# First routed row tile turned ahead of the last quarter of the shared expert's downward product

## What was changed

The first routed tile of each batch is turned inside the shared expert's second downward product, ahead of its last quarter, once the owners of the tiles are known (`m_owner`) and the tile has been gathered. The second tile is turned behind the first routed up product. The wait for `s_ac` ahead of the first turn is gone; a wait for `s_sc` stands ahead of the first turn through bank 4 instead.

```diff
@@ shared_down(b, g)
                 for j in range(TG):
+                    if g == NG - 1 and j == TG - 1:
+                        pe.wait_ge(q["m_owner"], b + 1)
+                        rows_turned(b, 0)
                     for c in range(FC):
                         last = product(bank_of(4)[:, j * P:(j + 1) * P], gu[:, c, j * P:(j + 1) * P], w2s[:, c, :],
                                        c == 0, c == FC - 1)
@@ products_turned(b, j)
                 n = RT * b + j
+                if j == 0:
+                    pe.wait_ge(q["s_sc"], NG * (b + 1))
                 pe.wait_ge(q["r_gu"], n + 1)
@@ routed(b)
-                pe.wait_ge(q["m_owner"], b + 1)
                 if b == 0:
                     pe.wait_ge(q["l_we"], 48)
-                pe.wait_ge(q["s_ac"], NG * (b + 1))
-                for j in range(2):
-                    rows_turned(b, j)
                 own = {}
                 for j in range(RT + 2):
                     if j < RT:
                         own[j] = expert_of(j)
                         rows_up(b, j, own[j])
+                    if j == 0:
+                        rows_turned(b, 1)
                     if j >= 2:
                         rows_down(b, j - 2, own.pop(j - 2))
                     if j + 2 < RT:
```

## The computation

```python
logits = flat @ gate_W.T
probs = softmax(logits); top_v, top_i = top_k(probs, 2)
gates = zeros((T, 8)).at[rows, top_i].set(top_v)
g = silu(einsum('td,edf->etf', flat, w1_e)); u = einsum('td,edf->etf', flat, w3_e)
out_e = einsum('etf,efd->etd', g * u, w2_e)
routed = einsum('te,etd->td', gates, out_e)
gs = silu(einsum('bsd,ndf->nbsf', h, w1_s)); us = einsum('bsd,ndf->nbsf', h, w3_s)
shared = einsum('nbsf,nfd->bsd', gs * us, w2_s) / 8
x = x + gb * (0.5 * shared + 0.5 * routed)
```

## The kernel as it stood

| | before |
|---|---|
| median of 3 runs | 478.26 us |
| the profiled execution's own time | 477.42 us |
| its span in the profile | 475.4 us |
| mean granted TensorE clock | 0.92 |
| TensorE busy (matmul) | 384.1 us, 81% |
| VectorE busy | 300.7 us, 63% |
| ScalarE busy | 272.5 us, 57% |
| GpSimd busy | 117.3 us, 25% |

### Profiler output for the unedited kernel

The page is one execution under the profiler, slowest core; times in us unless marked ns, Lnnn a source line. Parts: engine busy times, 40 slices in busy tenths (PEclk is TensorE's granted clock), DMA queues, the critical chain, the costliest instruction groups (busy, mean ns, idle before and its releaser), DMA issues. The chain is left out here.

```text
span 475.4 us, 7446 instructions
## 1 busy us (share of the span) xinstructions
PE 384.1 (81%) x2270; PEld 251.8 (53%) x2270; DVE 300.7 (63%) x846; ACT 272.5 (57%) x492; POOL 117.3 (25%) x164
## 2 busy tenths in 40 slices
PE   1689898888885776877799999849768889999970
PEld 1557444444444664455455555537654546667750
DVE  1854889999999466592767777754756722453224
ACT  2145488888888385632778888735853224555430
POOL 5530110000000000004355543230000235656330
PEclk9999999999998697698999999995967979999995
DMA  7980000000000001001011111000010311122104
GB/s 169 322 263 0 2 0 3 0 1 1 2 0 1 2 0 40 7 1 34 22 34 34 34 34 30 17 24 0 1 44 1 103 25 39 52 61 57 29 23 138
DMA packets 21863, 19.61 MB, mean 41 GB/s; under 512 B 6125, under 2 KB 17125, under 8 KB 21829
## 3 DMA queue, kind: packets, MB, share of 16 engines
q1 hardware_dynamic: 16432, 11.88, 8.5%
q0 software_dynamic: 3216, 6.21, 5.5%
q10 hardware_dynamic: 2180, 1.09, 0.8%
HBM read 14.06 MB, written 5.11 MB: 40 GB/s over the span
## 5 line engine op out<-in xcount | busy, mean ns | idle before, releaser
L402 POOL DMA_INDIRECT et<-rows_scratch,rows_from x46 | 45.6, 992 | 189.8 <-DVE rows_to L1066 141.3
L1183 PE MATMUL pb<-w,et 128*128 x184 | 90.6, 616 | 1.2 <-ACT et L627 1.2
L518 ACT ACTIVATE early<-s_all,kguess 128x1024 bf16<-128x1024 f32 x56 | 64.6, 1153 | 20.7 <-DVE kguess L825 11.9
L1111 DVE TENSOR_TENSOR el<-silu,pb 128x512 f32<-128x512 f32 x46 | 31.3, 681 | 67.4 <-ACT silu L635 67.4
L1183 PEld LDWEIGHTS pb<-w,el 128*128 128x128 f32 x368 | 47.0, 194 | 39.9 <-issue 39.9
L1183 PE MATMUL pb<-qk,qs 128*128 128x512 f32 x128 | 59.5, 600 | 3.1 <-ACT el L485 2.1
L1183 PE MATMUL pb<-w,el 128*128 x368 | 51.7, 284 | 12.4 <-ACT el L640 8.1
L409 POOL DMA_INDIRECT y_scratch<-et,rows_to x46 | 45.1, 982 | 52.9 <-DVE et L1119 46.8
L1283 PE MATMUL pb<-ident,el 128*128 128x128 f32 x256 | 39.5, 305 | 16.7 <-DVE el L943 11.5
L1283 PEld LDWEIGHTS pb<-ident,el 128*128 128x128 f32 x256 | 32.7, 157 | 30.9 <-issue 15.6
L1183 PEld LDWEIGHTS pb<-w,et 128*128 128x128 f32 x184 | 32.0, 194 | 27.1 <-issue 25.7
(11 more groups left out here) (236 smaller groups left out, 647.7 us busy)
## 6 DMA issues: line engine op xcount, KB each, us to landing
w<-in_L_ffn_w_e_dram SPq DMA_DIRECT2D x2, 2048.0 KB, 12.5
x_sb<-y_scratch SPq DMA_DIRECT2D x16, 128.0 KB, 2.3
rows_scratch<-x_sb SPq DMA_DIRECT2D x4, 256.0 KB, 2.3
out_dram<-x SPq DMA_DIRECT2D x8, 128.0 KB, 1.9
et<-rows_scratch,rows_from POOLq DMA_INDIRECT x46, 2.7
y_scratch<-et,rows_to POOLq DMA_INDIRECT x46, 2.3
x_sb<-in_L_attn_x_dram ACTq DMA_DIRECT2D x1, 512.0 KB, 5.9
x_sb<-in_L_attn_x_dram SPq DMA_DIRECT2D x1, 512.0 KB, 6.7
```

Source lines behind the costliest of these rows:

```text
L402: pool.indirect_dma_start(out=rows_in[:, n % 4, :], out_offset=None, in_=rows_d[b], in_offset=bass.IndirectOffsetOnAxis(ap=rows_from[:, b, ...
L518: act.activation(under[:, t % 2, :] if r == 3 and t < NT else ajunk, s_all[:, t, :], ACT.Sign, scale=-1.0, bias=col(kguess, t * 4 + r), ac ...
L1111: dve.tensor_tensor(gu_r[:, n % 2, :], silu[:, j % 3, :], bank_of(2 + n % 2), ALU.mult).then_inc(q["r_gu"], 1)
L1183: return pe.matmul(out, lhsT, rhs, start=start, stop=stop)
```

## On the chip

Faster: a run takes 1.4% less time than it did.

The changed kernel took 470.91 us, the median of 6 runs (469.89 to 472.26), beside 478.13 us of the kernel before on the same chips (6 runs, 476.81 to 479.14). The ratio is 0.986 with a 95% interval of 0.9841 to 0.988: faster by 6.7 us (5.7 to 7.6).

What follows compares the result with a forecast made beforehand. The prediction took TensorE's hand-over wait before each batch's first routed up product as the bound. Gains of 3.6 us for both batches plus 0.8 us for the clock made 4.4 us: 478.26 - 4.4 = 473.9 us, range 471.8 to 476.6.

Steps and rivals of the forecast that it cites:

- net 1.8 us per batch: Hand-over before the first routed up product: 2.4 us gained less 0.6 us for the second tile, 3.6 us reaching the end.
- 2.4 us gained per batch at the first up product: Hand-over after the shared expert's last downward product: removing the wait, first turn and copy starts the up product 2.4 us earlier.
- 0.6 us off per batch for the second tile's turn and copy: Second routed up product: waits for a turn and copy formerly ready, costing 0.6 us; first SiLU delayed about as much.
- 0.8 us for the clock: First up products of the second batch: the lower clock may vanish without the pause, worth 1.7 us, counted as 0.8.
- The strongest way to the other side: Lowered clock covers first and following up products in both batches, 1.8 us or more each: about 479.5 us; slower, chance 0.05.

## Review

### Why the prediction fell short

The prediction was 473.9 us (471.8 to 476.6); the changed kernel took 470.91 us, 0.9 us below the range, with a gain of 6.7 us instead of 4.4 us. The direction was right, and so was the mechanism, the wait taken out. What failed is the size of the sum's terms: above all the net 1.8 us per batch for the shorter hand-over, which by the profiles was 2.56 us in batch 0 and 1.96 us in batch 1. The hand-over is the stretch between the shared expert's last downward product and the first up product of the routed tiles.

The main cause of the measured gain is that TensorE's queue no longer stands behind VectorE's scaling of the shared sum and its addition to x, a result that the routed tiles don't need. With that wait alone left out, and no turn moved into the downward product, the kernel was 4.8 us faster (3.2 to 6.4), and in its trace the second up product of each batch stood within 0.1 us of its place in the changed kernel. Whether the early turn adds anything to this in the time is not settled, as the two intervals overlap. With the wait alone put back into the changed kernel, the whole gain was gone: ratio 1.0013 (0.9993 to 1.0033) to the kernel before.

Point by point:

- **2.4 us gained per batch at the first up product: a little too small.** The profiles show it 2.77 us earlier in batch 0 and 2.61 us in batch 1. The turn inside the downward product was charged 0.2 us; the product with the turn in it lasted 5.58 us (215.37 to 220.95) against 5.47 us, so it cost 0.1 us.
- **0.6 us off per batch for the second tile's turn and copy, net 1.8 us: the step that failed.** The deduction was right at the second up product and too much for what follows in batch 0. From first to second up product 0.7 us more went by (2.63 against 1.93 us). With both tiles turned early these 0.7 us vanished, but the kernel took only 0.3 us less, a difference the intervals don't settle. In batch 0 ScalarE's first SiLU was held back by 0.4 us (2.40 us behind the first up product instead of 2.02), not 0.6, so VectorE, whose search starts with it, got its first product 2.40 us earlier. Net, batch 0 came out 2.56 us ahead at its last tile instead of 1.8, and batch 1 without the clock 1.96 us (3.65 less 3.67 - 1.98). That is 0.9 us more than the sum had: 0.6 us of it from the first up products and the rest from the deduction.
- **0.8 us for the clock: not shown to be wrong, but tied too firmly to the second batch.** The forecast took the lower clock (0.50, 1.2 GHz) for a feature of the second batch and discounted its 1.7 us by half. In the pair of profiles the whole 1.7 us came back there. Over many executions it was less: filling both pauses of the kernel before with useless products made it 1.3 us faster (0.4 to 2.2), which is about the clock's price by itself, and filling the second batch's alone 1.1 us (-0.1 to 2.4). Another estimate, from the timed executions: over the 46 of the kernel before, 0.01 more of mean granted clock went with 2.3 us less, and the six of the changed kernel had 0.923 in the mean against 0.920, which makes 0.7 us. So 0.8 lies inside what was measured.

  The fall occurs in the first batch too, where the profile of the kernel before happened not to show it: with the pause left as it was, another execution ran the first batch's up products in 3.40 us instead of 1.98. In six profiled pauses of full length the clock was at the lower level behind three (one of four in the first batch, both in the second), in ten shortened or filled ones behind none. What the first batch adds is open: in that other execution only 0.5 us of the 1.42 us was left at the batch's last tile, and a lower stretch that the kernel before has later in the same loop was missing. With the change in the second batch alone the kernel gained 3.1 us, so that 3.6 us of the 6.7 go to the first, but that holds hand-over and clock together.
- **The strongest way to the other side, a lower clock over more products without the pause, did not come.** The granted clock over the first up products was 1.00 in both batches. (Its terms, 2 x 1.4 us gained and 2 x 1.8 us lost, add up to 479.1 us and not to the 479.5 us that it gave.)

Added up: 2.6 + 2.0 us of shorter hand-over by the profiles and 1.3 us of clock by the filled pauses make 5.9 us, inside the interval of 5.7 to 7.6. The remaining 0.8 us to the middle of that interval are not attributed, and the forecast had nothing for them.

The Trainium skill, in "TensorE: Matmul & The Clock Gate", Part 1: The HAM clock gate, says that the lower clock is the default which activity lifts, and that the monitor's window is free-running, so that the change falls at different places from run to run. On the second point this case's traces agree, as far as they show the effect and not its cause: the same instructions behind the same pause ran at either level in different executions, 1.98 us or 3.40 us.

One thing was not seen at all. The wait held back not only the turns but also TensorE's read of the expert's number into a register. In the kernel before, that read started at 221.9 us, ran beside the turn and ScalarE's copy (up product at 222.89) and cost nothing visible. With the wait put back behind the early turn, it stood alone on the path: 1.13 us in batch 0 and 0.91 us in batch 1 from VectorE's end to the up product, although the tile had long been ready. With the second tile's late turn costing another 0.7 us, that is why the early turn gained nothing while the wait stood: it needs the queue ahead of the product free as well. No run took the read away, so its price is read from the order of the records and not from a difference.

### What to carry to other kernels

Look at what a wait in an in-order queue holds back beside the instruction that it was written for; here an addition that the next stage never reads held up its turns and its register reads, and dropping that wait alone gave 4.8 us (3.2 to 6.4) where the whole change gave 6.7. Follow a deduction to the end of the loop that it delays before it is taken off in full: of 0.6 us in batch 0, 0.2 us was left at the last tile. Price a pause of TensorE with the clock that may fall behind it, in every place with such a pause, and by timed runs, as one profile shows one draw of it. Of moving work ahead of a pause and removing what makes the pause, try the removal first: the early place by itself gained nothing while the wait stood.

### What the runs showed of the hardware

- A hand-over of 2.6 us, in which TensorE did at most two turns of a tile, was followed by the lower clock in three of six cases, and the products behind it took 1.4 to 1.7 us longer each time (3.40 or 3.67 us instead of 1.98). In the one such case of batch 0 the last tile was only 0.5 us later than in the kernel before, whose trace has a lower stretch later in that loop that this one lacks. Products of no use in the pause were followed by products of 1.98 us in all three cases and, in both batches, made the kernel 1.3 us faster though they added work.
- A register read on TensorE's queue followed by a product that uses it took about 1 us from wait to product, with 0.30 us for the load and 0.15 us for the register work in the records. Issued while the product before still ran, it cost no idle time (no wait ahead of the first up product of the changed kernel).
